# A two-layer token tower: two DVE jobs and one TensorE transpose move to other slots of layer 0

### Which function is being tuned?

```python
h = tok(x, ...)                     # 6 embeddings, ternary linear 96 -> 64, layer norm
h = h + L0_attn(layernorm(h))       # linear attention, 8 heads, elu(q)+1, elu(k)+1
h = h + L0_ffn(layernorm(h))        # below
h = h + L1_attn(layernorm(h))       # softmax over 1024 positions, 8 heads
h = h + L1_ffn(layernorm(h))

def L0_ffn(x):                      # HID = 256, E = 8
    H = gelu(x @ W1 + b1)
    probs = softmax(H @ Wg + bg)
    assign = argmax(probs)
    out = 0
    for e in range(8):
        y = H @ Wd[e] + bd[e]
        out = out + where(assign == e, probs[:, e:e+1] * y, 0)
```

### What does the change do?

On TensorE, the transpose of the selected weights (`weights_turn`) stands before the first experts of slot 3 rather than after tile 1, and writes bank 7 rather than 5; the residual matmuls follow tile 0 rather than tile 1. Of the two spreads of slot 9, which stood together after tile 14, the first now follows tile 13 and the second tile 14. On DVE, `compare` of the next pair moves from slots 4 and 9 to the ends of slots 2 and 8, and `moments` of the first sequence from slot 9 to slot 8, ahead of that `compare`.

```diff
@@ scalar
                     if n == 3 and back is not None:
                         done("wturn", back + 1)
-                        act.activation(wT[:], ps[5][:, 0:P], ACT.Copy).then_inc(E["wT"], 1)
+                        act.activation(wT[:], ps[7][:, 0:P], ACT.Copy).then_inc(E["wT"], 1)
@@ tensor
                     done("wsel", pair + 1)
-                    pe.transpose(ps[5][:, 0:P], wsel[:].rearrange("p j t e -> p (j t e)"), k.ident[:]).then_inc(E["wturn"], 1)
+                    pe.transpose(ps[7][:, 0:P], wsel[:].rearrange("p j t e -> p (j t e)"), k.ident[:]).then_inc(E["wturn"], 1)
@@
+                    if back is not None and n == 3:
+                        weights_turn(back)
                     for step in range(3):
                         if back is not None:
                             for tile in L_TILES[n][step:step + 1]:
                                 experts(back, tile)
-                                if tile == 1:
-                                    weights_turn(back)
+                                if tile == 0:
                                     residual(back)
-                        if n == L_SLOTS - 1 and step == 1 and front is not None:
-                            for j in range(2):
-                                spread(front, j, 2)
+                        if n == L_SLOTS - 1 and step < 2 and front is not None:
+                            spread(front, step, 2)
@@ vector
                     if front is not None and n == 4:
                         for j in range(2):
                             scaled(front, j, 1, xn[:, j]).then_inc(E["xn2"], 1)
-                        compare(front + 1, 0)
@@
                             outputs(back, tile)
+                        if n == 8:
+                            moments(link, back, 0)
+                        if n == 9:
+                            moments(link, back, 1)
                     elif n == 9:
                         for j in range(2):
                             scaled(front, j, 2, xn3[:, j]).then_inc(E["xn3"], 1)
-                    if front is not None and n == 9:
-                        compare(front + 1, 1)
-                    if back is not None and n == 9:
-                        for j in range(2):
-                            moments(link, back, j)
+                    if front is not None and n in (2, 8):
+                        compare(front + 1, n // 8)
```

### What does the profiler show before the change?

The page is one execution under the profiler, slowest core; times in us unless marked ns, Lnnn a source line. Parts: engine busy times, 40 slices in busy tenths (PEclk is TensorE's granted clock), DMA queues, the critical chain, the costliest instruction groups (busy, mean ns, idle before and its releaser), DMA issues. The chain is left out here.

```text
span 4988.3 us, 122822 instructions
## 1 busy us (share of the span) xinstructions
PE 4654.1 (93%) x42323; PEld 2071.8 (42%) x42323; DVE 3649.8 (73%) x6356; ACT 3173.9 (64%) x3464; POOL 2208.9 (44%) x2149
## 2 busy tenths in 40 slices
PE   5999979999999999999999979999999999999965
PEld 3434423333333333333333334444444444444433
DVE  4666756666666666666666678888888888888878
ACT  2443426666666666666666638888888888888844
POOL 2233243333332323233333346666666666666656
PEclk9999989999999999999999979999999999999976
DMA  4211100000000000000000000000000000000001
GB/s 101 68 50 50 50 1 2 1 2 1 2 1 2 1 2 1 2 1 2 2 2 1 1 1 3 3 3 3 3 3 3 3 3 3 3 3 3 3 7 27
DMA packets 43766, 52.86 MB, mean 11 GB/s; under 512 B 33416, under 2 KB 33544, under 8 KB 43144
## 3 DMA queue, kind: packets, MB, share of 16 engines
q1 hardware_dynamic: 40440, 44.03, 3.5%
q10 hardware_dynamic: 2704, 0.72, 0.1%
HBM read 39.73 MB, written 4.19 MB: 9 GB/s over the span
## 5 line engine op out<-in xcount | busy, mean ns | idle before, releaser
L1687 DVE TENSOR_REDUCE a_mp<-psum 128x1 f32<-128x512 f32 x2072 | 1325.2, 686 | 678.3 <-PE psum L1564 673.9
L2413 DVE TENSOR_REDUCE f_mp<-psum 128x1 f32<-128x512 f32 (+2 forms) x2352 | 1475.4, 684 | 213.1 <-PE psum L2235 200.2
L1532 ACT ACTIVATE a_prob<-psum,escale 128x1024 f32<-128x1024 f32 x1024 | 1087.0, 1110 | 535.1 <-PE psum L1613 534.8
L2195 ACT ACTIVATE f_prob<-psum,escale_f 128x1024 f32<-128x1024 f32 x1152 | 1247.4, 1112 | 225.3 <-PE psum L2304 110.1
L1621 PE MATMUL psum<-a_prob,a_v 128*64 128x512 f32 x4104 | 996.7, 606 | 0.0
L2235 PE MATMUL psum<-f_kf,f_qf 64*128 64x512 f16 (+2 forms) x3658 | 658.9, 309 | 35.4 <-DVE f_mp L2413 24.5
L2049 POOL TENSOR_SCALAR f_hi<-f_raw,part 128x512 f16<-128x512 f32 x324 | 506.5, 1563 | 418.1 <-ACT f_raw L2153 411.8
L1452 POOL TENSOR_TENSOR a_u<-a_og,a_inv 128x512 f32<-128x512 f32 x129 | 134.4, 1042 | 1166.1 <-DVE a_inv L1702 1166.1
L2325 PE MATMUL psum<-f_prob,f_vh 128*32 128x512 f32 (+3 forms) x6144 | 614.7, 495 | 6.4 <-DVE f_oc L2435 5.6
L2304 PE MATMUL psum<-f_qf,f_kf 64*128 64x512 f16 (+3 forms) x3074 | 505.9, 329 | 39.4 <-ACT f_og L2158 18.2
L1621 PEld LDWEIGHTS psum<-a_prob,a_v 128*64 128x64 f32 x4104 | 249.4, 136 | 506.8 <-issue 501.0
(11 more groups left out here) (440 smaller groups left out, 6750.8 us busy)
## 6 DMA issues: line engine op xcount, KB each, us to landing
idx<-in_itok_BS_dram SPq DMA_DIRECT2D x36, 512.0 KB, 6.4
idx<-in_itok_BS_dram SPq DMA_DIRECT2D x54, 256.0 KB, 7.6
idx<-in_x_dram SPq DMA_DIRECT2D x18, 256.0 KB, 3.8
a_qh<-a_rowT SPq DMA_DIRECT2D x258, 1.0 KB
out_dram<-h SPq DMA_DIRECT2D x16, 256.0 KB, 2.6
f_qf<-f_rowT SPq DMA_DIRECT2D x130, 4.0 KB, 1.7
wd<-in_L_ffn_Wd_dram SPq DMA_DIRECT2D x2, 256.0 KB
bd<-in_L_ffn_bd_dram ACTq DMA_DIRECT2D x16, 2.0 KB
```

What stands on the lines that cost most here:

```text
L1532: act.activation(prob[:, part], k.psum[:, pair:pair + 2].rearrange("p b n -> p (b n)"), ACT.Exp, scale=k.escale[:]).then_inc(s.read, 1)
L1687: dve.tensor_reduce(mp[:, tg % 2, t + 4 * r, c:c + 1], bank_of(j + r), X, ALU.max)\
L2195: act.activation(prob[:, u % NPF], k.psum[:, pair:pair + 2], ACT.Exp, scale=k.escale_f[:])\
L2413: dve.tensor_reduce(side[:, at[0]:at[-1] + 1:step], bank_of(j + r)[:, 0:len(at) * width].rearrange("p (a b) -> p a b", b=width), X, ALU.ma ...
```

### How fast was the old version?

| | |
|---|---|
| median of 3 runs | 4988.96 us (4980.26 to 4990.07) |
| profiled execution, its own time | 4990.07 us |
| its span | 4988.3 us |
| mean granted clock of TensorE | 0.965 of full speed |
| PE busy, whole span | 4654.1 us (93%) |
| DVE busy | 3649.8 us (73%) |
| ACT busy | 3173.9 us (64%) |
| POOL busy | 2208.9 us (44%) |
| layer 0, about 120 to 700 us: PE, DVE busy | 539.70, 385.00 of 580.00 us |

### Faster or slower?

Slower: a run takes 1.8% more time than it did.

| | before | after |
|---|---|---|
| median of 4 runs | 4989.51 us | 5076.61 us |
| span of the profiled execution | 4988.3 us | 5081.7 us |
| mean granted clock | 0.965 | 0.957 |
| last DVE instruction of layer 0 starts at | 695.79 us | 782.82 us |

The ratio after to before is 1.0181, 95% interval [1.0164, 1.0199]. Layer 0 ends 87.03 us later (last row of the table), and the medians differ by 87.1 us. So the difference arises in layer 0. The two profiled executions differ by 93.4 us; the other 6.4 us lie behind layer 0, where no kernel of this document differs from another and where their profiled executions take between 4283 and 4299 us.

A forecast was written before the change was run, and what follows sets the result against it. The prediction took TensorE, nearly always busy in layer 0, as the bound. Seven iterations of 8.8 us (6.0 + 2.8) made 62 us, and the slow clock 8 us, on 4989.51 us: 5059 us, range 5030 to 5090.

The forecast's parts named there:

- The work taken away from the end of the iteration: DVE's compare and moments after the last expert output: removal gains nothing, as the next reciprocal still waited 1.30 us for ScalarE.
- The tail: End of slot 8, moments and compare ahead of the reciprocal: costs 3.1 + 3.2 - 0.3 = 6.0 us an iteration.
- The early transpose: Slots 2 and 3, transpose ahead of the experts: TensorE idles about 2.8 us an iteration, waiting for the selected weights.
- The compare in slot 2: Compare moved from slot 4 to slot 2: delays DVE by 3.17 us, but in parallel with TensorE's wait for the weights.
- The slow clock: TensorE at granted clock 0.50 after longer waits: an estimated 1 to 2 us in some iterations, together 8 us.
- The ends of the layer: Iterations outside the loop: gains and losses of 3 to 4 us that cancel.

### Why the kernel became slower, and what the prediction had of it

The kernel took 5076.61 us after the change against 4989.51 us before. The main cause: VectorE, working in order, now does a moments block (the mean and variance of a finished sequence, 3.4 us) and a compare (the one-hot tokens, 2.7 us) ahead of the reciprocal on which TensorE's next spread depends, and TensorE, the engine that bounds layer 0, idles 5.88 us in each of seven iterations. With only this part of the change the kernel was 1.13% slower, of 1.81% for the whole. The rest is the transpose of the selected weights, which was put ahead of experts that could already run: TensorE waits 2.79 us for the weights. With the moments and the compare put back and this part kept, the kernel was 0.75% slower. Behind each of the two waits TensorE runs at 1.2 GHz for a while, which makes its matmuls in layer 0 take 26.6 us more. The Trainium skill, "TensorE: Matmul & The Clock Gate", the table at its head, calls VectorE's queue strictly first in, first out; the trace agrees, as the reciprocal started at 370.01, straight behind the compare, although ScalarE had finished its input more than 5 us earlier.

- **The work taken away from the end of the iteration was off the path: right.** The prediction read a wait of 1.30 us for ScalarE behind that work and counted no gain. After the change the same reciprocal waits 5.23 us for ScalarE, and from the first hidden matmul of an iteration to the second spread of slot 2 TensorE takes the same 16.5 us as before.
- **The tail, a moments block and a compare ahead of the reciprocal of slot 9: the mechanism and the wait were right.** Predicted were 3.1 + 3.2 - 0.3 = 6.0 us an iteration, measured 5.88 us. The two durations were off by a few tenths in opposite directions, which was luck: the moments took 3.4 us, as two of their operations ran beside GpSimd's sums (0.89 and 0.83 us rather than 0.69), and the compare 2.73 us, as GpSimd was idle there. With the compare alone put back, the wait was 3.00 us.
- **The early transpose: right.** Predicted 2.8 us, measured 2.79 us.
- **The compare in slot 2 runs in parallel with the wait of the transpose: right, but only in this company.** With this compare alone put back to slot 4 the ratio was 1.0172, which cannot be told from 1.0181. With the transpose late it costs 20 us. Two delays that hide each other cannot be priced one at a time: with only the transpose put back the kernel gained 13 us (16 us in the trace of layer 0) where I had expected 31.
- **The slow clock: the term that was mis-sized.** The prediction gave it 8 us in all; measured are 26.6 us. In all seven iterations, and behind the wait for the weights in the last pass too, the wait is followed by slow matmuls: the next four of the experts take 2.5 to 3.8 us rather than 1.88 to 1.98, and the granted clock is 0.50 in the iteration looked at. When useless matmuls filled the two waits, the kernel came 30 us back, from 1.0181 to 1.0121. I had taken the slow stretch of the profile before as a rate of 1 to 2 us in some iterations. That profile has it in two of seven (four matmuls of slot 2 take 3.37 and 3.59 us there, 2.3 us in the other five), but behind the longer waits it came every time, twice in each iteration.
- **The ends of the layer: expected to cancel, and they nearly do.** The pass with a front alone ends 0.8 us earlier (ScalarE's copy of the gates at 135.10 instead of 135.94 us). The last pass, from the first hidden matmul (644.51 before, 726.90 after) to the last DVE instruction of the layer, takes 55.92 us instead of 51.28. Together that is 3.8 us of loss where none was counted.

The sum as measured in the trace: TensorE idles 61.3 us more, its matmuls take 26.6 us more, and the first pass ends 0.8 us earlier, which makes the 87 us of the medians. The prediction had 62 us of waits and said 5059 us; the missing 18 us are the clock. Its range of 5030 to 5090 us held the result.

What is not settled: why the slow stretch falls so differently from one iteration to the next. In slot 2, four matmuls took 3.59 us in one iteration of the kernel before and 2.30 us in an iteration after, with the same waits of 0.96 and 0.42 us ahead of them. Nor was the new order of the two spreads of slot 9 tried without the rest. It was kept when the moments and the compare were put back, and in the loop of that kernel TensorE no longer waited for a reciprocal in slot 9, so it shows no cost by itself. How much of the 5.88 us the old order would have filled, with the matmuls of tile 14 ahead of both spreads, stays open.

### What carries over to other kernels?

Before a block of work moves on an engine that works in order, look for the next instruction behind its new place that the bounding engine waits for, and read how long that one's inputs have been ready: the block costs its length less that slack. A gap that the profile shows at the old place is no gain if the engine waits for something else there anyway. When TensorE gets a wait of several microseconds in an iteration, add the slow clock behind it as a term of its own; here it was 27 us beside 61 us of waits, and matmuls that compute nothing were worth more than idling.

### What did the runs show of the hardware?

Two things I had not expected. First, the slow clock cost 27 us beside 61 us of waiting, and six plus three useless matmuls in an iteration removed it: the granted clock from 120 to 640 us was 0.93 after the change and 0.99 with them, as before the change. Second, the same compare of four operations takes 2.73 us when GpSimd is idle and 4.42 us when it stands beside GpSimd's sums, and a GpSimd sum over 128x512 beside it took 1.60 us rather than 1.26. The Trainium skill, "GPSIMD Engine Reference", section 8, says that GpSimd shares its SBUF interfaces with VectorE and contends with VectorE instructions in a two-port mode or with two SBUF inputs; the times of this pair agree with such a sharing, and no run here shows which of the two conditions the compare meets. The move to slot 8 thus made the compare itself cheaper by 1.7 us, on the wrong side of the path.
